# Layer 1's attention operands: the six pairs of parts stored row by row between each other in SBUF, in place of one block of partitions for each

## The edit

For each pair r, the rows go to partitions r, r + 6, r + 12 and so on up to r + 90, in place of 16 neighbouring ones. The sources in HBM, the sizes, the number of DMAs, their order and their semaphores stay. `qx` and `kx` are changed alike, so each partition still holds matching parts, and the same 96 partitions are filled. The list of instructions is the same on every engine, row for row. Layer 0 has its own loads and is not touched.

```diff
 def load_operands(L, sp, qs, ks, qx, kx, b, sem):
+
+    step, rows = len(L.pairs), len(L.pairs) * L.HD
     for r, (qp, kp) in enumerate(L.pairs):
-        lo, hi = r * L.HD, (r + 1) * L.HD
-        sp.dma_start(qx[lo:hi, :, :].rearrange("d h n -> d (h n)"),
+        sp.dma_start(qx[r:rows:step, :, :].rearrange("d h n -> d (h n)"),
                      qs[ds(b, 1), qp, :, :, :].rearrange("o d h n -> (o d) (h n)")).then_inc(sem, 16)
-        sp.dma_start(kx[lo:hi, :, :].rearrange("d g n -> d (g n)"),
+        sp.dma_start(kx[r:rows:step, :, :].rearrange("d g n -> d (g n)"),
                      ks[ds(b, 1), kp, :, :, :].rearrange("o d g n -> (o d) (g n)")).then_inc(sem, 16)
```

## The program it belongs to

```
q = (x @ Wq.T) -> 16 heads of 16;  k, v = x @ Wkv.T -> 4 heads of 16      # rope on q and k
q = q / norm(q) * qk_temp;         k = k / norm(k);     k, v repeated 4 times
allowed = (row >= col) & (row - col < 32)
scores = einsum('bhqd,bhkd->bhqk', q, k);  scores = where(allowed, scores, -1e30)
attn = softmax(scores);  out = einsum('bhqk,bhkd->bhqd', attn, v) @ Wo.T
```

## Baseline

| What | Value |
| --- | --- |
| Median of 3 runs | 2918.74 us (2916.7 to 2921.69) |
| The profiled execution's own time | 2916.45 us |
| Its span, first to last instruction | 2914.6 us |
| TensorE busy | 2340.3 us, 80% of the span |
| VectorE busy | 1515.9 us, 52% |
| ScalarE busy | 1271.8 us, 44% |
| Mean granted TensorE clock | 0.898 of full speed |

### Profiler output for the unedited kernel

One profiled execution on the slowest core, in us unless ns is written; L12 is line 12 of the kernel. 1 busy time (PEld: TensorE's weight loads), 2 busy tenths in 40 slices (PEclk: granted clock), 3 DMA queues, 4 the chain that ended last, 5 costly groups with the idle time before them and its releaser, 6 DMA issues. The chain is left out here.

```text
span 2914.6 us, 50627 instructions
## 1 busy us (share of the span) xinstructions
PE 2340.3 (80%) x16563; PEld 1571.3 (54%) x16592; DVE 1515.9 (52%) x1881; ACT 1271.8 (44%) x2261; POOL 823.8 (28%) x1037
## 2 busy tenths in 40 slices
PE   7768888888886799989476454598899699999961
PEld 5412222222224577766354343467577699999961
DVE  3768888888863423336377210143333354555544
ACT  2548888888880243325300143302444243434320
POOL 2800110111000222226500000000570466666556
PEclk9969999999998899999788677785899899999985
DMA  3721111111113000002478567541020222223114
GB/s 135 228 73 61 58 59 58 61 57 57 61 47 124 0 0 0 0 20 69 98 92 100 72 109 110 115 178 34 22 101 5 95 79 72 79 75 106 45 55 148
DMA packets 148472, 215.44 MB, mean 74 GB/s; under 512 B 25417, under 2 KB 106345, under 8 KB 143721
## 3 DMA queue, kind: packets, MB, share of 16 engines
q1 hardware_dynamic: 142208, 197.00, 26.5%
q0 software_dynamic: 6144, 16.79, 1.9%
HBM read 123.40 MB, written 89.52 MB: 73 GB/s over the span
## 5 line engine op out<-in xcount | busy, mean ns | idle before, releaser
L1274 DVE TENSOR_REDUCE att_top<-att_ps_m 128x2 f32<-128x1024 f32 x512 | 603.0, 1221 | 116.5 <-PE att_ps_m L1113 116.5
L1248 ACT ACTIVATE att_prob<-att_ps_s 128x512 f32<-128x512 f32 x1024 | 528.8, 602 | 108.4 <-PE att_ps_s L1129 108.3
L1129 PE MATMUL att_ps_s<-att_qx,att_kx 51*128 51x512 bf16 x1024 | 294.2, 383 | 79.1 <-ACT att_prob L1248 79.1
L2282 POOL TENSOR_TENSOR exp_hid_low<-exp_hid,exp_hid_high 128x256 fp32r<-128x256 f32 x320 | 242.8, 779 | 207.4 <-DVE exp_hid_high L2319 207.4
L1140 PE MATMUL att_ps_o<-att_prob,att_v 128*32 128x512 f32 x2048 | 274.5, 608 | 0.1
L2319 DVE CAST exp_hid_high<-exp_hid 128x256 fp32r<-128x256 f32 x320 | 191.1, 614 | 95.1 <-ACT exp_hid L2252 94.2
L1113 PE MATMUL att_ps_m<-att_kx,att_qx 48*128 48x512 bf16 x1024 | 201.9, 391 | 28.0 <-DMA att_v<-v_rows 21.0
L1129 PEld LDWEIGHTS att_ps_s<-att_qx,att_kx 51*128 51x128 bf16 x1024 | 78.8, 94 | 245.0 <-ACT att_prob L1248 210.8
L1045 POOL TENSOR_TENSOR att_neg<-att_zero,att_top 128x16 f32<-128x16 f32 x64 | 14.2, 222 | 629.4 <-DVE att_top L1274 629.4
L2252 ACT ACTIVATE exp_hid<-exp_ps_h,exp_b 128x256 f32<-128x256 f32 x320 | 152.2, 476 | 71.8 <-PE exp_ps_h L128 71.6
L127 PE MATMUL exp_ps_h<-exp_x_high,exp_w_low 128*128 128x256 f32 x640 | 182.8, 286 | 0.0
(11 more groups left out here) (288 smaller groups left out, 5262.2 us busy)
## 6 DMA issues: line engine op xcount, KB each, us to landing
o_rows<-att_o SPq DMA_DIRECT2D x96, 256.0 KB, 2.1
exp_w<-in_exp_w SPq DMA_DIRECT2D x16, 1024.0 KB
att_qx<-q_parts SPq DMA_DIRECT2D x128, 96.0 KB
max_qx<-q_parts SPq DMA_DIRECT2D x48, 256.0 KB
att_qx<-q_parts SPq DMA_DIRECT2D x48, 256.0 KB
expert_rows<-row_zero SPq DMA_DIRECT2D x42, 256.0 KB, 3.0
exp_rows<-expert_rows SPq DMA_DIRECT2D x42, 256.0 KB
expert_out<-exp_y SPq DMA_DIRECT2D x40, 256.0 KB
```

The source lines that it names most:

```text
L1129: pe.matmul(ps_s[bank(kt, i)][:, :], kx[u][lo:lo + ROWS_S, kt * P:(kt + 1) * P], qx[u][lo:lo + ROWS_S, jj, :], start=True, stop=True).then ...
L1248: act.activation(prob[:, kt % 2, HEADS[h], :], ps_s[bank(kt, h)][:, :], ACT.Exp, scale=SCALE).then_inc(s_prob, 1)
L1274: dve.tensor_reduce(top[w][:, :, m:m + 1], ps_m[m % RING][:, :, :], AX.X, ALU.max).then_inc(s_top, 1)
L2282: pool.tensor_tensor(hid2[v][1][:, f, :], hid[f % KEEP][:, :], hid2[v][0][:, f, :].bitcast(FP32), ALU.subtract).then_inc(s_hid_low, 1)
```

## Forecast, written ahead of the run

The prediction took slow operand transfers, 121 GB/s into 16 neighbouring partitions, to bound the maxima and attention 1. Terms 8.5 + 9.2 + 9.1 + 3 + 52.5 = 82 us, off 2916.45, gave 2834 us, range 2814 to 2872.

## Timing with the edit

The kernel now needs 2.6% less time.

The changed kernel takes 2844.75 us (median of 4 runs, 2836.09 to 2846.74), the kernel before 2919.86 us. The ratio is 0.9736 with a 95% interval of 0.9716 to 0.9755: 2.6% faster, about 75 us. The forecast was 2834 us, 82 us less, with a range of 2814 to 2872. The profiled execution of after took 2836.09 us and its span is 2834.3. That is 80 us less than the span before, but only 75.4 of them lie in the two stages, from the first load of the maxima to the last copy of attention 1; in the rest of the program this one execution was 5 us shorter. The three others (2844.64 to 2846.74) lie only 73 to 75 us under the median before.

The account below looks back on a forecast made before the run.

Parts of the forecast that it names:

- E: Six stalls in attention 1's loop, values queued behind operands: 8.75 us saved each, 52.5 us (0 to 56).
- D: A 6.1 us stall early in attention 1, put down to issue: 3 us saved, between 0 and 6.1.
- A: First batch of the maxima, first load's issue to TensorE's start: 19.3 us becomes 10.8, 8.5 saved (0 to 11.6).
- B: Later batches of the maxima: every second one waits for its load; three times 3.05 us saved, 9.2 us.
- C: First batch of attention 1, issue to first score, 21.6 us: 9.1 us saved (0 to 13.4).
- The rule of the Trainium skill: SBUF partition writes: 16 ports, shared by four neighbours and by partitions 32 apart; gives 242 GB/s, 8.1 us a batch.
- the row that I chose: Operand loads in both stages: the output stage's 255 GB/s taken as their new rate, 7.7 us a batch.
- half the effect: Rival for both stages' operand loads: rows still meet, 181 GB/s, 55 us saved, 2861 us; chance 0.11.
- nothing: Rival for both stages' loads: row length, source or single rows set the pace; 121 GB/s stay, 2916 us; chance 0.07.
- slower: Rival for both stages' loads: steps of six make more rows meet; at 109 GB/s, 2936 us; chance 0.04.

Follow-up runs that it names:

- the change once more: The changed kernel, unaltered, run again beside the other experiments on one chip, against the kernel before: 2848.03 us, ratio 0.9753.
- the run with the maxima alone: Steps of six in the maxima stage only, attention 1 keeping blocks of 16, against the kernel before: 2897.66 us, ratio 0.9949.
- The run in portions: Steps of six, with attention 1's later-batch loads issued in four portions behind four groups' values; 2818.56 us, ratio 0.9698 to the kernel before.
- the run with fewer transfers: Steps of six, but attention 1 loads the keys' parts for the first two batches only; 2830.06 us, ratio 0.9696 to the kernel before.

## Review

### Why the prediction was right or wrong, point by point

The mechanism was right: these loads are slow because of where they land, and with them the waits of both stages shrink. The sum of 82 us was 7 us more than the two stages gave up. That it came so near is in part luck: the largest term, E, gave 11 us less than forecast, and 6 of these were made up by D, which was a guess, and by a term that was not in the sum. The terms, from the two profiled executions:

| Term | Forecast | Measured |
| --- | --- | --- |
| A, first batch of the maxima, until its first score | 8.5 | 8.1 |
| First batch of the maxima itself | 0 | 1.1 |
| B, later batches of the maxima | 9.2 | 7.9 |
| C, first batch of attention 1 | 9.1 | 9.0 |
| D, stall on issue | 3 | 8.0 |
| E, the rounds of attention 1 | 52.5 | 41.3 |
| Sum | 82 | 75.4 |

(C is taken from the first load to the first copy of a product, D between the first two copies, E from there to the last copy.) In the trace of the change once more the two stages gave up 71.7 us: single executions differ by some microseconds.

**A and C** held: 7.7 us for a batch's bytes was about right. The engines could carry the 1,966 thousand bytes in 7.4 us at 265 GB/s, and the issue, which I had at 5.5 us, takes 7.6 by itself.

**The first batch** of the maxima was not in the sum, and its 1.1 us belong to the one execution and not to the change. Before, TensorE works at a granted clock of 0.50, its lower level of 1.2 GHz, for the first 8.6 us of that batch; after, for 3.7 us. Before and after, the first line of each being the slow stretch:

```profile
1459.88:1468.50 8.62, 8.62 (x63) 7.11 (x64) 5.38 (x7) 0.00 (x0) 0.00 (x0) 0.50 1.08 125
1468.50:1481.20 12.70, 8.46 (x87) 5.79 (x85) 10.10 (x16) 0.00 (x0) 0.00 (x0) 0.99 0.40 45
```

```profile
1454.47:1458.20 3.73, 3.73 (x30) 3.20 (x31) 1.88 (x3) 0.00 (x0) 0.00 (x0) 0.52 0.95 208
1458.20:1474.67 16.47, 11.71 (x121) 8.13 (x118) 13.77 (x20) 0.00 (x0) 0.00 (x0) 1.00 0.18 42
```

In both it had idled ahead, 33.7 and 25.9 us. But in the run with the maxima alone, with the same loads as after and an idle of 26.1 us, it was at 0.50 for 9.1 us, and the batch took 21.3 us as before:

```profile
1457.08:1466.20 9.12, 9.12 (x66) 7.33 (x67) 5.51 (x7) 0.00 (x0) 0.00 (x0) 0.50 0.69 153
```

So the shorter idle does not bring the clock up sooner; what does stays open.

**B**: the three waits are gone, but the seven intervals between the stores of the maxima, 134.8 us, are 19.26 us each on average, and not the 19.1 of the undisturbed ones before:

```profile
1474.67 0.39 SPq L832 DMA_DIRECT2D shift<-max_parts  x1
...
1609.50 0.33 SPq L832 DMA_DIRECT2D shift<-max_parts  x1
```

The other kernels with steps have 135.7 to 136.1 us here. What lengthens some intervals to 19.4 us or more was not settled.

**D** was a guess, and the 8.0 us lie above even its upper bound of 6.1. The two copies were 11.5 us apart before and 3.5 after, so the 6.1 us of the stall went and some slow work behind it. Before, up to the end of the stall and from there to the second copy; the granted clock fell to 0.61 behind the stall, and it is 1.00 between the two copies after:

```profile
1659.83:1666.00 6.17, 0.22 (x1) 0.10 (x1) 0.69 (x1) 1.28 (x1) 0.00 (x0) 0.79 0.85 126
1666.00:1671.40 5.40, 5.02 (x87) 3.95 (x88) 0.03 (x1) 2.43 (x3) 0.00 (x0) 0.61 0.06 16
```

The stall also ends when the operands' traffic does: the engines' share is 0.85 up to 1666 us and 0.06 behind. That the stall depends on how the operands are loaded in attention 1 is shown: it is there in all three kernels with blocks in that stage (6.1, 6.4 and 6.6 us) and in none of those with steps. That the packet of code in the earlier trace rows was what was late is still only an inference from its place.

**E** is the step that failed in size. It put the values at 11.8 us after the round's first load, and they came at 13.3; a round became 24.5 us, not 22.5. The sum took the issue as it was before for its floor, and let the operands arrive at 255 GB/s. "Nothing is added or removed on any engine" was right of the instructions and wrong of their time: a load that steps through the partitions costs SyncE 0.17 us more, so the store comes 8.8 to 9.4 us after the first load, where it had come after 6.5 to 6.9 in most rounds (the 8.1 us of the round in the earlier trace rows hold one issue of 1.93 us). At this pace 13 transfers, 2,015 thousand bytes, take 8.35 us to issue, 241 GB/s at most, and what arrives while they are issued is close to it, with the engines not busy all the time:

```profile
1676.00:1684.00 8.00, 4.83 (x112) 3.91 (x110) 0.69 (x1) 5.74 (x7) 0.00 (x0) 0.96 0.87 236
```

Behind the issue the last operands are not through yet, so the values take 3.6 us from their issue and not 2.1. The forecast that a wait of about 6 us would stay in each round, set by the issue of 13 transfers ahead of the values, was right in kind; it was 7.5 us. The run in portions removed it by taking both the issue and the operands' traffic out of the way of the values, and the run with fewer transfers suggests that the issue was the larger part.

The rule of the Trainium skill that the prediction cites (SBUF — State Buffer, section "Door 1: The DMA port swizzle (why [64,N] ≈ [32,N])") came nearer than the row that I chose: two rows on the fullest port gave an estimate of 242 GB/s, and the stretch after the first load shows 244, in the other kernels with steps of six 224 to 243. Some of that is luck, as the issue allows no more than 259 there. With steps of two, where by the map every port has two rows and the engines were busy all the time (1.04), it is 218. The runs with steps of two and four (218 and 216) agree that rows 32 partitions apart still meet.

Of the rivals, half the effect would have shown a rate of 181 GB/s, nothing 121, slower less; 244 excludes all three.

### What to carry to other kernels

When a load writes few partitions with long rows and the DMA engines are busy all the time at a fraction of the rate that they reach elsewhere, try the same rows farther apart; where rows may come in any order, this costs no instruction, but each issue can take longer (here 0.59 us in place of 0.42). Divide GB/s by the engines' share to see whether rows meet. Then look at what small transfers stand behind the large ones in the same queue: here the order of issue was worth another 1.4% on top of the placing. With blocks it was worth 1.8% by itself, and then the transfers filled the rounds; neither replaces the other.

### What the runs showed of the hardware that was not expected

- A DMA issued from SyncE whose destination steps by two, four or six partitions takes 0.59 us to issue where 16 neighbouring ones take 0.42, and 0.51 to 0.54 in the loops in place of 0.32 to 0.37. The size of the step makes no difference.
- Destinations of 16 rows in steps of four over 64 partitions, for four pairs of the six, are no faster than steps of two over 32 for all (216 and 218 GB/s).
- TensorE's stall on issue at its first pass through the code of attention 1 was 6.1 to 6.6 us with slow operand loads and was not seen with fast ones.
